# Attention output of a fused early-fusion block: division by the row sums moved to the PSUM exit, and a split float32r projection of three heads at a time

**Profile.** How to read it: one execution, slowest core, us unless ns; L and a number is a source line. 1 busy time by engine, 2 the same in 40 slices (tenths; PEclk the granted TensorE clock), 3 DMA queues, 4 the chain that set the end, 5 groups by cost and what they waited for, 6 DMA issues and landing times. The chain is left out here.

```text
span 2632.1 us, 50631 instructions
## 1 busy us (share of the span) xinstructions
PE 2463.6 (94%) x16424; PEld 2228.4 (85%) x16424; DVE 1775.5 (67%) x3345; ACT 1479.1 (56%) x3125; POOL 238.1 (9%) x371
## 2 busy tenths in 40 slices
PE   8999999977989999899999989999789999999999
PEld 8999999976878878788887878878668988898888
DVE  8988888855767767577676767767664355435543
ACT  4444444425767767677676767767564354435442
POOL 0000000000111111111111110111210011001000
PEclk9999999998999999999999999999989999999999
DMA  3000000012212222121221212122310000000000
GB/s 120 20 20 20 16 20 20 8 54 65 57 44 56 53 52 65 44 64 45 57 52 44 65 44 65 44 57 60 96 47 7 6 0 6 6 6 0 6 6 6
DMA packets 52332, 100.43 MB, mean 38 GB/s; under 512 B 9264, under 2 KB 13872, under 8 KB 50864
## 3 DMA queue, kind: packets, MB, share of 16 engines
q1 hardware_dynamic: 52144, 98.11, 14.4%
HBM read 26.49 MB, written 3.34 MB: 11 GB/s over the span
## 5 line engine op out<-in xcount | busy, mean ns | idle before, releaser
L228 PE MATMUL tok_acc<-tok_w,tok_feat 128*128 128x192 f32 x3456 | 565.5, 327 | 10.5 <-ACT tok_feat L183 10.5
L228 PEld LDWEIGHTS tok_acc<-tok_w,tok_feat 128*128 128x128 f32 x3456 | 564.0, 191 | 11.7 <-issue 10.5
L673 DVE TENSOR_REDUCE at_negmax<-at_slot 128x1 f32<-128x544 f32 (+1 forms) x480 | 341.8, 712 | 149.4 <-PE at_slot L781 148.2
L680 DVE TENSOR_TENSOR at_pt_l<-at_bank,at_pt_h 128x512 fp32r<-128x512 f32 (+3 forms) x672 | 364.0, 554 | 77.4 <-ACT at_pt_h L585 67.0
L578 ACT ACTIVATE at_prob<-at_slot,at_negmax 128x544 f32<-128x544 f32 (+1 forms) x480 | 341.5, 711 | 129.8 <-DVE at_negmax L673 128.7
L585 ACT ACTIVATE at_pt_h<-at_bank 128x512 fp32r<-128x512 f32 (+3 forms) x672 | 317.8, 488 | 116.0 <-PE at_bank L802 98.5
L802 PE MATMUL at_bank<-at_ident,at_prob 128*128 128x128 f32 (+1 forms) x1920 | 294.0, 275 | 31.4 <-DVE at_pt_l L680 29.0
L802 PEld LDWEIGHTS at_bank<-at_ident,at_prob 128*128 128x128 f32 (+1 forms) x1920 | 205.1, 131 | 71.4 <-issue 62.8
L541 POOL TENSOR_TENSOR h<-at_scaled,h 128x192 f32 (+1 forms) x288 | 162.7, 593 | 1132.9 <-ACT at_scaled L605 1132.9
L779 PE MATMUL at_slot<-at_k_s,at_q_s 128*128 128x272 f32 (+1 forms) x960 | 225.6, 317 | 22.5 <-issue 16.4
L183 ACT ACTIVATE tok_feat<-tok_turn 128x1024 f32<-128x1024 f32 x96 | 101.6, 1058 | 233.4 <-PE tok_acc L228 215.2
(11 more groups left out here) (181 smaller groups left out, 4300.7 us busy)
## 6 DMA issues: line engine op xcount, KB each, us to landing
at_k_s<-at_qk_h SPq DMA_DIRECT2D x196, 136.0 KB, 2.4
at_q_s<-at_qk_h SPq DMA_DIRECT2D x98, 136.0 KB, 2.3
at_q_s<-at_q_l SPq DMA_DIRECT2D x98, 136.0 KB, 2.4
at_q_z<-at_qk_h SPq DMA_DIRECT2D x98, 136.0 KB, 2.4
tok_x<-in_x_dram SPq DMA_DIRECT2D x40, 256.0 KB, 2.7
tok_w<-in_w_tok_dram SPq DMA_DIRECT2D x4, 1152.0 KB, 9.7
out_dram<-h SPq DMA_DIRECT2D x8, 384.0 KB, 2.7
at_prob<-in_w_qkv_dram SPq DMA_DIRECT2D x2, 1152.0 KB, 6.6
```

The source lines that it names most:

```text
L228: last = pe.matmul(acc[t][:, 0:D], feat[:, s, kind, jj, t * P:(t + 1) * P], w[:, k, :], start=(k == 0), stop=(k == NKU - 1))
L673: dve.tensor_reduce(negmax[0:tq, n, i:i + 1], slot_view(slot_of[step], tq, HALF), AXXY, ALU.max, negate=True).then_inc(max_ok.sem, 1)
L680: last = dve.tensor_tensor(dst, src, high.bitcast(F32), ALU.subtract)
```

**Starting point.**

| what | value |
|---|---|
| median of 3 runs | 2633.13 us (2632.09 to 2633.62) |
| profiled execution: its own time, its span | 2633.86 us, 2632.1 us |
| busy share of the span: PE, PEld, DVE, ACT, POOL | 94%, 85%, 67%, 56%, 9% |
| granted TensorE clock, mean | 0.985 |
| 1120 to 1280 us, inside the attention, busy us of 160: PE, DVE, ACT, POOL | 149.41, 113.01, 114.44, 21.77 |
| PE waits between 800 and 2130 us: for `at_pt_l`, before the transposes L802 | 25.1 us in 69 waits |
| the same, for `at_o_s`, before the projection L828 | 5.6 us in 7 waits |

**Reference program.**

```python
h = _L0_tok_ref(x, L0_tok_freq_bands, L0_tok_W)          # (8, 512, 192)
h = jnp.concatenate([h, txt], axis=1)                    # (8, 544, 192)
h = h + _L0_attn_ref(_layernorm(h), w_qkv, w_o)
h = h + _L0_ffn_ref(_layernorm(h), phi, w1, b1, w2, b2)

# _L0_attn_ref
qkv = jnp.einsum('bpv,havn->bhapn', x, w_qkv)            # 12 heads, n = 64
attn = jax.nn.softmax(jnp.einsum('bhqn,bhkn->bhqk', q, k) / 8, axis=-1)
out = jnp.einsum('bhqk,bhkn->bhqn', attn, v)
return jnp.einsum('bpi,ij->bpj', heads_side_by_side(out), w_o)   # w_o: (768, 192)
```

**Patch.** The inverse row sums of a head (`rinv`, query on the partition) go to DRAM as one row of 640 elements and come back broadcast to 128 partitions in `at_share`. VectorE multiplies the PSUM result `at_o` by it, into `at_share`. ScalarE copies this to float32r (`at_oh`), GpSimd subtracts to get the low rest of the upper 64 partitions (`at_os`), and a DMA puts the high part into the other 64 partitions of `at_os`. The projection runs after every third head: for each of 5 row tiles, now all of 128 rows, 6 float32r matmuls of 192 columns accumulate 3 heads; VectorE adds the 5 tiles to `h`. `w_o` is split once at the start. The ScalarE multiplications and the GpSimd additions are gone.

```diff
+GROUP = 3
...
+            elif name == "Y":
+                if 0 <= head < NH and head % GROUP == GROUP - 1:
+                    steps.append(("Y", head))
...
-        wo = sb("at_wo", [P, NH, D])
+        woh, wos = (sb(n, [P, NH, D], F32R) for n in ("at_woh", "at_wos"))
...
+            def inverses_to_row(b, n):
+                rinv_ok.wait(sp, b, n + 1)
+                take_wait(sp, sp_taken)
+                share_in.wait(sp, b, 16 * n)
+                sp.dma_start(inv_row[0, :].rearrange("(t p) -> p t", p=P), rinv[:, n, :],
+                             allow_slow_non_contiguous=True).then_inc(row_in.sem, 16)
+            def row_to_all(b, n):
+                row_in.wait(sp, b, 16 * (n + 1))
...
+                sp.dma_start(share[:, :], inv_row[0:1, 0:N].broadcast_to([P, N])).then_inc(share_in.sem, 16)
+            def high_to_stack(b, n):
+                g = n % GROUP * N
+                oh_ok.wait(sp, b, n + 1)
+                sp.dma_start(os[HD:P, g:g + N].bitcast(F32), oh[0:HD, g:g + N].bitcast(F32)).then_inc(os_in.sem, 16)
...
+                    oh_ok.wait(pool, b, n + 1)
...
+                    pool.tensor_tensor(os[0:HD, g:g + N], share[0:HD, :], oh[0:HD, g:g + N].bitcast(F32),
+                                       ALU.subtract).then_inc(os_ok.sem, 1)
...
-                        o_full.wait(act, b, step[1] + 1)
-                        act.activation(o_s[:, :].rearrange("p (a n) -> p a n", a=2), o_ps[:, :, 0:HALF],
-                                       ACT.Copy).then_inc(o_out.sem, 1)
-                    elif kind == "Y":
...
-                            last = act.activation(scaled[0:TQ[t], n % 2, t - 2, :], src, ACT.Copy,
-                                                  scale=rinv[0:TQ[t], n, t:t + 1])
+                        n, g = step[1], step[1] % GROUP * N
+                        o_out.wait(act, b, n + 1)
+                        act.activation(oh[:, g:g + N], share[:, :], ACT.Copy).then_inc(oh_ok.sem, 1)
...
+                    elif kind == "PV" and step[2] == NTILE - 1:
+                        n = step[1]
+                        share_in.wait(dve, b, 16 * (n + 1))
+                        o_full.wait(dve, b, n + 1)
+                        halves = share[:, :].rearrange("p (a n) -> p a n", a=2)
+                        dve.tensor_tensor(halves, o_ps[:, :, 0:HALF], halves, ALU.mult).then_inc(o_out.sem, 1)
                     elif kind == "Y":
...
+                            last = dve.tensor_tensor(row, src, row, ALU.add)
...
-                        o_out.wait(pe, b, n + 1)
-                        for t, tq in enumerate(TQ):
...
-                            last = pe.matmul(dst, o_s[:, rows], wo[:, n, :], start=True, stop=True)
+                        oh_ok.wait(pe, b, n + 1)
+                        os_ok.wait(pe, b, n + 1)
+                        os_in.wait(pe, b, 16 * (n + 1))
...
+                            for g in range(GROUP):
+                                rows = slice(g * N + t * P, g * N + (t + 1) * P)
+                                head = n - GROUP + 1 + g
+                                pe.matmul(dst, oh[:, rows], woh[:, head, :], start=(g == 0), stop=False)
+                                last = pe.matmul(dst, os[:, rows], wos[:, head, :], start=False, stop=(g == GROUP - 1))
```

More of the change, by code:

```diff
@@ L335, in attn_order @@
                     steps.append(("QK", n // 2 + 1, n % 2))
+            elif name == "Y":
+                if 0 <= head < NH and head % GROUP == GROUP - 1:
+                    steps.append(("Y", head))
             elif 0 <= head < NH:
-                steps.append(("Y", head) if name == "Y" else ("PV" if name in "pP" else name, head, i))
+                steps.append( ("PV" if name in "pP" else name, head, i))
     return steps
@@ L356, in attn_phase @@
 def attn_phase(nc, sem, h, aps):
-    w0_d, w1_d, wo_d = aps
+    w0_d, w1_d, wo_d, inv_row = aps
     W3 = 3 * NH * HD
@@ L393, in attn_phase @@
         pt_h, pt_l = (sb(n, [P, NTILE, N], F32R) for n in ("at_pt_h", "at_pt_l"))
-        o_s = sb("at_o_s", [P, N])
+        share = sb("at_share", [P, N])
+        with nc.sbuf_tensor("at_stage_o", [P, NH * D], F32) as stage_wo:
+            pass
+        stage_o = stage_wo[:, :]
+        oh, os = (sb(n, [P, GROUP * N + NTILE * P - N], F32R) for n in ("at_oh", "at_os"))
         negmax, rowsum, rinv = (sb(n, [P, NH, NTILE]) for n in ("at_negmax", "at_rowsum", "at_rinv"))
-        scaled = sb("at_scaled", [P, 2, NTILE - 2, D])
         slots = [ps(f"at_slot{i}", [P, 2, 512]) for i in range(2)]
@@ L421, in attn_phase @@
         rinv_ok = Tally(sem("at_rinv_ok"), NH)
-        added, scaled_ok, pool_added = Tally(sem("at_added"), NH), Tally(sem("at_scaled_ok"), 2 * NH), Tally(
-            sem("at_pool_added"), 3 * NH)
+        row_in, share_in, os_in = (Tally(sem(n), 16 * NH) for n in ("at_row_in", "at_share_in", "at_os_in"))
+        oh_ok, os_ok = Tally(sem("at_oh_ok"), NH), Tally(sem("at_os_ok"), NH)
+        added = Tally(sem("at_added"), 2 * NH // GROUP)
+        sp_taken = sem("at_sp_taken")
         taken = sem("at_taken")
@@ L468, in wait_slot_free @@
                 "S": lambda: (exp_ok, unit[1] * NTILE + unit[2] + 1),
-                "Y": lambda: (added, unit[1] + 1),
+                "Y": lambda: (added, 2 * (unit[1] // GROUP) + 1),
             }[kind]()
-            if kind == "Y":
-                scaled_ok.wait(eng, b, 2 * unit[1] + 1 - (scaled_ok.per if k < back else 0))
             tally.wait(eng, b, count - (tally.per if k < back else 0))
@@ L480, in wait_bank_free @@
             else:
-                scaled_ok.wait(eng, b, 2 * unit[1] + 2 - (scaled_ok.per if k < 2 else 0))
+                added.wait(eng, b, 2 * (unit[1] // GROUP) + 2 - (added.per if k < 2 else 0))
         @block.sync
@@ L488, in _, with stack_q @@
             sp.dma_start(stage[:, W3:2 * W3], w1_d).then_inc(w_in[1], 16)
-            sp.dma_start(wo[:, :, :].rearrange("p h d -> p (h d)"), wo_d).then_inc(w_in[2], 16)
-            def stack(it, p):
+            sp.dma_start(stage_o, wo_d).then_inc(w_in[2], 16)
+            for s in (row_in, share_in, os_in):
+                s.start(sp)
+            def stack_q(it, p):
                 s = stacked[p % 2].sem
@@ L499, in stack, with stack_k @@
                     sp.dma_start(dst.bitcast(F32), src.bitcast(F32)).then_inc(s, 16)
+            def stack_k(it, p):
+                s = stacked[p % 2].sem
+                a, z = slice(0, HD), slice(HD, P)
                 proj_h.wait(sp, it, qk_index[("QK", p, 1)] + 1)
@@ L504, in stack @@
                     sp.dma_start(dst.bitcast(F32), src.bitcast(F32)).then_inc(s, 16)
-            sp.wait_ge(zeros_ok, 4)
-            stack(-1, 0)
-            with sp.Fori(0, NB) as b:
-                for p in [*range(1, NP), 0]:
-                    stack(b, p)
+            def inverses_to_row(b, n):
[6 more added lines that the diff above has]
+                row_in.wait(sp, b, 16 * (n + 1))
+                take_wait(sp, sp_taken)
+                oh_ok.wait(sp, b, n)
+                take_wait(sp, sp_taken)
+                os_ok.wait(sp, b, n)
+                sp.dma_start(share[:, :], inv_row[0:1, 0:N].broadcast_to([P, N])).then_inc(share_in.sem, 16)
[3 more added lines that the diff above has]
+                sp.dma_start(os[HD:P, g:g + N].bitcast(F32), oh[0:HD, g:g + N].bitcast(F32)).then_inc(os_in.sem, 16)
+            sp.wait_ge(zeros_ok, 6)
+            stack_q(-1, 0)
+            stack_k(-1, 0)
+            with sp.Fori(0, NB) as b:
+                for n in range(NH + 2):
+                    if 0 <= n - 1 < NH:
+                        inverses_to_row(b, n - 1)
+                    if n % 2 and n // 2 + 1 < NP:
+                        stack_k(b, n // 2 + 1)
+                    if 0 <= n - 2 < NH:
+                        high_to_stack(b, n - 2)
+                    if 0 <= n - 1 < NH:
+                        row_to_all(b, n - 1)
+                    if n % 2 == 0 and n // 2 + 1 < NP:
+                        stack_q(b, n // 2 + 1)
+                    if n == NH - 1:
+                        stack_q(b, 0)
+                        stack_k(b, 0)
             sp.wait_ge(stacked[0].sem, (NB + 1) * stacked[0].per)
@@ L528, in _ @@
             pool.memset(pt_l[:, NTILE - 1, :].bitcast(F32), 0.0).then_inc(zeros_ok, 1)
-            pool_added.start(pool)
+            pool.wait_ge(w_lo, 3)
+            pool.memset(oh[:, GROUP * N:].bitcast(F32), 0.0).then_inc(zeros_ok, 1)
+            pool.memset(os[:, GROUP * N:].bitcast(F32), 0.0).then_inc(zeros_ok, 1)
+            os_ok.start(pool)
             with pool.Fori(0, NB) as b:
                 for n in range(NH):
-                    if n == 6:
-                        ln.scale(pool, b)
[L534 to L542, removed]
+                    g = n % GROUP * N
+                    oh_ok.wait(pool, b, n + 1)
+                    take_wait(pool, ln.taken)
```

(77 more changed lines are left out.)

**Outcome.**

| | before | after |
|---|---|---|
| median | 2632.84 us (4 runs) | 3381.65 us (4 runs; 3374.84 to 3386.9) |
| span of the profiled execution | 2632.1 us | 3381.3 us |
| PE busy, and the rest of the span | 2463.6, 168.5 us | 2617.2, 764.1 us |
| granted clock, mean | 0.985 | 0.887 |

What follows compares the result with a forecast made beforehand. The prediction took TensorE to bound the attention. Its terms: 2633 less 70 for cheaper projections, plus 26 for batch ends, 7 for splitting w_o and 10 for VectorE's lag, give 2606 us, range 2570 to 2690 us.

Steps and rivals of the forecast that it cites:

- the trip through DRAM: Inverse row sums written to DRAM and broadcast back: perhaps 7 us, mostly hidden in a 12 us stage, nothing in the sum.
- The projection: Three heads' 30 float32r matmuls of 192 columns: 2.9 to 3.8 us per group, sparing TensorE about 70 us.
- The rival: Narrow float32r projection matmuls no faster than plain f32: three heads 11.0 us, kernel near 2850 us; chance of slower 0.40.
- The batch's end and the start: Longer unhidden way to each batch's last projection, 3.3 us more, 26 us over 8; splitting w_o at start, about 7 us.
- VectorE's lag: VectorE's work per head rises from 0.74 to about 1.3 us, with fewer projections between transposes to hide it: about 10 us.

**Why the prediction failed.**

The forecast was 2606 us, 2570 to 2690; the time was 3381.65 us.

**The main cause.** The 640 inverse row sums of a head are written to DRAM as single elements of 4 bytes that lie side by side. This write takes 9.4 us, and copies between SBUF partitions that are sent meanwhile (to `at_k_s` and `at_os`) are released only when it ends. TensorE waits 406 us for these copies instead of 6. It waits 194 us before the transposes instead of 29, and VectorE, which works in order, sits 212 us before the product with the broadcast row. Where the broadcast read a quickly written row instead, and the slow write went to a row that nobody reads, these two fell to 94 and 65 us. TensorE's clock is lower as well: 0.84 granted on average from 1200 to 1600 us, against 1.00 before, and after an idle time of 6.45 us the projection's matmuls step every 0.21 us, which is the level of 1.2 GHz, instead of 0.11 us at 2.4 GHz. With the same bytes written in 128 pieces of 20 bytes the kernel took 2742.57 us: 639 of the 749 us are this write. When the 640 elements were written besides these pieces, to a row that nobody reads, it took 3230.23 us with the elements side by side and 2779.49 us with 64 bytes from one to the next: it is their lying side by side that makes the write slow.

**The failed step: the trip through DRAM.** The prediction gave the inverses "perhaps 7 us" and let them hide in most of a 12 us stage, at no cost. Write and broadcast took 9.4 and 4.7 us, more than the stage. Worse, the step asked only who waits for the result, not what the write does to the other copies in flight. That was the larger part: with the slow write beside a quick one, read by nobody, the kernel still took 3230.23 us. Nor was a quick write free: with 20-byte pieces in the loop the kernel took 56 us more than with no write there. The diff carried the hint, a transposing access pattern with a flag that allows a slow non-contiguous transfer, and no row of before had such a DMA to take a time from.

**The projection: right at the full clock only.** A group of three heads was put at 2.9 to 3.8 us; at the full clock it takes 3.4 us, against 5.5 us for three heads before: 68 us over 32 groups, where 70 were forecast. The rival, a narrow float32r matmul no faster than plain f32, did not hold: 192 columns step in 0.11 us and 256 in 0.12 us. But the forecast took the full clock for granted. With no write in the loop, the eight groups at the batches' ends start at a lower clock after a wait of 3.8 us each and take 18 us more, and TensorE's total busy time fell by only 43 us (2463.6 to 2420.6). These 18 us are most of the missing 25, an estimate from the groups' lengths. In the changed kernel itself every one of the 32 groups comes after a wait of 4.5 to 13.6 us for `at_os` and takes 5.6 to 6.7 us to its last matmul's end, against 3.6 at the full clock: nothing was gained there.

**The batch's end and the start: the waits right.** 26 us were forecast for the longer way to a batch's last projection, and in the kernel without the write TensorE waits there 30.7 us instead of 6.4. What the clock costs after such a wait, the 18 us above, was not in the sum. The 2.4 us for the copy were right, but not read from the row given for them: its 2.38 us are the time to issue four copies, about 0.6 us each. That a copy lands in 2.4 us stands in the list of DMAs on the profile's page of the kernel before. The first head's inverses are ready 8.5 us later than before, where 7 us were forecast.

**VectorE's lag: mis-sized.** It was put at 10 us. In the kernel without the write, TensorE waits 78.8 us before the transposes for `at_pt_l` instead of 29.0: 50 us. Whether this comes from VectorE's added work or from fewer projections between the transposes wasn't separated. With this term at 50 us, nothing is left of the gain: with no write in the loop at all the kernel took 2686.82 us, 54 us more than before. The measured terms add up to 2675 us: 2633 less 68, plus 18 for the clock, 24 for the batches' ends, 8.5 for the start, 50 for this wait and 9.45 for the one write at the start. The other 12 us weren't traced. So even the plan without its worst part would have ended slower, not 27 us faster.

The wrong steps on the way, in the experiments: that the write harms through the order of its queue (with the write on ScalarE's queue the kernel took 3369.72 us), and that its time goes by the number of its pieces (with 256 elements instead of 640 it took 3244.43 us). The cause that stood is the neighbourhood: 640 elements set 64 bytes apart cost 37 us where side by side they cost 488 us (2779.49 and 3230.23 against 2742.57 us without them).

**What to carry to other kernels.**

Before sending a small vector across partitions through DRAM, look at how many single elements will lie side by side as separate pieces, and write each partition's run as one piece, or set single elements 64 bytes apart. Price a DMA twice: for those who wait for it, and for every other copy that is sent while it runs, also from another engine's queue. And where TensorE is the bound, a saving of matmul time comes back only if the other engines' in-order work keeps pace: here 68 us of cheaper projections were outweighed by 94 us of new waits without any slow DMA in the loop.

**What the runs showed of the hardware.**

- A write of single 4-byte elements side by side took 9.4 us for 640 elements and 8.5 us for 256 (medians, from its issue to that of the next step); 128 pieces of 20 bytes took 3.2 us in the median, 1.5 at least. If the elements of one place are done one after another, 9.4 less 1.5 us makes about 0.5 us for each in a place of 64 bytes (16 elements), or 0.06 us in one of 512 bytes (128 elements): estimates. Neither the order nor the size of the place was seen in a record.
- The Trainium skill, page "DMA: Bandwidth & Descriptors", section "Specifications", says that below 512 bytes a transfer does a read-modify-write. No run here shows the read-modify-write itself. What the runs show is that small pieces are not slow as such: the kernel was as quick with elements 64 bytes apart (2779.49 us) as with elements 512 bytes apart (2782.48 us), and took 3230.23 us with them side by side.
- Copies between SBUF partitions were held until the slow write to DRAM ended, even from another engine's queue: the copy issued 0.78 us after the write on ScalarE's queue released TensorE 9.6 us after that write's issue, where copies between partitions landed in 2.4 us before.
- A float32r matmul of 192 columns steps in 0.11 us and one of 256 in 0.12 us, so a quarter fewer columns save about a twentieth of the time (0.112 and 0.119 us over a group of 30).
- The same projection matmul of 192 columns steps in 0.11 us at a granted clock of 1.00 and in 0.21 us at 0.50, the levels of 2.4 and 1.2 GHz. The slow step was seen after waits of TensorE of 3.8 us (at the batches' ends, with no write in the loop) and of 6.45 us (in the changed kernel).
